# Preparing a ConvLSTM kernel's weights: maxima through TensorE, powers at once

## The chip, the cores and the metric

The kernel runs on one core of one Trainium2 chip. The metric is the device time of one execution in microseconds (us); lower is better. Engines: TensorE (PE, with PEld for its weight loads), VectorE (DVE), ScalarE (ACT), GpSimd (POOL), and SyncE (SP), which issues DMAs.

## The reference

One "metaformer" layer on x of shape (16, 128, 64, 64) in float32:

```python
x = x + conv_lstm(ln_c(x))          # ln_c: normalised over the 128 channels
t = to_tokens(x)
t = t + ffn(ln_t(t))                # ln_t: over the channels again
# conv_lstm: scan over the 64 image rows, h and c of shape (16, 128, 64)
z = conv1x3(W_is * mask, row) + b_is + conv1x3(W_ss, h) + b_ss   # 4*128 outputs, mask keeps taps 0, 1
i, f, o, g = sigmoid(z0), sigmoid(z1), sigmoid(z2), tanh(z3)
c = f * c + i * g;  h = o * tanh(c)
# ffn: Wx = t @ W.T; batch norm over all tokens; then y = sigmoid(Wx_t + y @ V.T), 4096 steps
```

The scan over 64 rows is serial, and so is the recurrence of the second part.

## The kernel before, in words

Channels lie on the 128 partitions; a row is 16 * 64 = 1024 columns in two halves of 512 (`g`). The main loop works on the 64 image rows, `t` from -3 to 66; each engine runs its own list of work for each `t`, and semaphores alone order the engines. In step `t` the statistics of row t+3, the spreading of the statistics of row t+2, the normalisation of row t+1, the gates of row t and the later stages of rows t-1 to t-3 are worked on. So three steps, -3 to -1, only fill this pipeline. A second stage, after the loop, runs the 4096-step recurrence of `ffn` in slices.

A row's way to TensorE: SP loads `xt` (transposed, for statistics) and `x`. VectorE takes the moments (L776 to L788). GpSimd raises the variances to the power -0.5 (`root`, L649). SP stores the result to `stats_scratch` and reads it back spread over all partitions into `bc` (L263, L270). GpSimd normalises (L654, L656), forms differences of neighbours (L664), ACT casts them to float16 high parts (L523, L534), and GpSimd subtracts for the low parts (L684, L687). TensorE needs high and low parts (`nlo_done`), since each product is computed as three float16 matmuls, with weights that are split likewise (`wc[0]`, `wc[1]`). Each gate is `shared` (L364, sums of taps on column pairs), a copy by ACT (L567), and `gate` (L386).

Before that the weights are prepared. ACT issues their loads. VectorE (`measure_weights`, in step -3) forms the two sums of taps X01 and H01, negates X0 and H0, and reduces each gate's largest magnitude in each partition; GpSimd reduces these five numbers over the partitions (L690, `partition_all_reduce`); VectorE (`split_weights`, in step -2) rounds the maxima down to powers of two, takes the scales and computes the low parts (L768, L771), after ACT has computed the high ones (`split_weights_hi`, L491, L492). TensorE waits for all of it once, with `weights_ready` at step 0.

Each engine runs in order. On GpSimd, `root` stands behind the normalisation and differences of the same step, and the all-reduce at the end of step -3, ahead of the first `root`. SP's reading of a row's statistics waits until the row before has been normalised, as `bc` is one buffer. `root` and `normalize` are called from `row` in GpSimd's block.

Of the kernel before, what the change touches and what calls it, by code (L numbers as in the profile page):

```python
# [28 lines left out]
I32 = mybir.dt.int32  # L29
# [31 lines left out]
PREP_MOST, PREP_SCALES = 7, 11  # L61
# [30 lines left out]
def build(nc, x_d, xt_d, wis_d, wss_d, bis_d, bss_d, wf_d, v_d, gamma_d, beta_d, out_d, force_exact=False):  # L92
# [4 lines left out]
    with ctx:  # L97
# [38 lines left out]
        peaks = carve(18)  # L136
        wf = [carve(C, F16, "extra") for _ in range(2)]
# [17 lines left out]
        most, most_all = small[:, 14:19], small[:, 26:31]  # L155
# [9 lines left out]
        z_ps = [*gate_ps, p_ps]  # L165
        moments = p_ps[:, 0:BLOCKS * 2].rearrange("c (i s) -> c i s", s=2)
# [4 lines left out]
        prep, prep_pool, split_hi = sem("prep"), sem("prep_pool"), sem("split_hi")  # L171
# [166 lines left out]
        def _(pe):  # L338
# [5 lines left out]

            def triple(k, row, hi, lo):

                return [(wc[0][:, k, row], hi), (wc[0][:, k, row], lo), (wc[1][:, k, row], hi)]
# [5 lines left out]
            def shared(r, g, k, t):  # L353

                if k == 0 and g == 0:
                    pe.wait_ge(nlo_done[1], r.count(2, 1))
# [45 lines left out]
            def ffn_half(r, half, t):  # L402
                if half == 0:
                    pe.wait_ge(nlo_done[2], r.count(1, 1))
# [9 lines left out]
            def row(r, stats1, spread1, ln1, gates, tokens, ln2, late, t):  # L414
                if t == 0:
                    pe.wait_ge(weights_ready, 1)
# [60 lines left out]
        def _(act):  # L477
            act.wait_ge(constants, 1)

# [3 lines left out]
            for dst, src in ((v_sb, v_d), (bias_is, bis_d), (bias_ss, bss_d), (gamma, gamma_d), (beta, beta_d)):  # L483
                act.dma_start(dst, src).then_inc(loaded, 16)
            nc.scalar.preload_act_table_set("sigmoid_and_others")
# [150 lines left out]
        def _(pool):  # L636

            nc.gpsimd.memset(ident, 1.0).then_inc(prep_pool, 1)
            pool.wait_ge(prep_pool, 1)
# [27 lines left out]
            def row(r, stats1, spread1, ln1, gates, tokens, ln2, late, t):  # L667
                ahead, before, two = r + 1, r + -1, r + -2
                if ln2:
# [7 lines left out]
                if spread1 or tokens:  # L677
# [10 lines left out]
                if t == -3:  # L688
                    pool.wait_ge(prep, PREP_MOST)
                    nc.gpsimd.partition_all_reduce(most_all, most, C, bass.bass_isa.ReduceOp.max).then_inc(prep_pool, 1)  # L690

# [22 lines left out]
        def _(dve):  # L714
# [16 lines left out]
            for g in range(G):  # L731
                ins = nc.vector.memset(cell[g], 0.0)
            ins.then_inc(constants, 1)

            def measure_weights():

                dve.wait_ge(w_in["is"], 16)
                step(nc.vector.tensor_tensor(raw_c[:, X01], raw_c[:, X0], raw_c[:, X1], ALU.add), prep, 1)
                step(nc.vector.tensor_scalar(raw_c[:, X0], raw_c[:, X0], -1.0, None, ALU.mult), prep, 2)
# [211 lines left out]
```

## Time and profile before

| | |
|---|---|
| runs, median of 3 | 1802.55 us (1801.6 to 1802.81) |
| profiled execution | 1801.56 us, span 1799.7 us |
| TensorE busy | 1628.5 us, 90% |
| VectorE busy | 1233.5 us, 69% |
| ScalarE busy | 1288.3 us, 72% |
| GpSimd busy | 1303.6 us, 72% |

The span lies between the first and the last instruction of the program; the execution's time is 1.9 us more. The busy shares are means over a start (to about 69 us), the row loop (to about 1535 us) and the tail, which have different limits.

### The profile page before, as it was taken

The numbers are of one execution on the slowest core, as the hardware profiler recorded it, in microseconds if no ns is written. First come the engines' busy times: TensorE is split into PE (matmuls) and PEld (weight loads), VectorE is DVE, ScalarE is ACT, GpSimd is POOL, SyncE is SP. The second block draws the span as 40 slices with busy tenths as digits, with TensorE's granted clock in tenths as the row PEclk, the third lists the DMA queues.
The fourth block names the chain that finished last, engine by engine and source line by source line (L and its number), as shares of the span: only waits on it lengthen the run. The fifth ranks groups of instructions, "written<-read, shape, count | busy, mean of one in ns | idle before, by whom it ended". The sixth has DMA issues, their size and how long they took to land.

```text
span 1799.7 us, 38244 instructions
## 1 busy us (share of the span) xinstructions
PE 1628.5 (90%) x13820; PEld 1414.9 (79%) x13820; DVE 1233.5 (69%) x4010; ACT 1288.3 (72%) x2242; POOL 1303.6 (72%) x595
## 2 busy tenths in 40 slices
PE   0799999999999999999999999999999998397760
PEld 0688888888888888888888888888888887285650
DVE  5577777777777777777777777777777766496760
ACT  1677777777777777777777777777777777296650
POOL 2788888888888888888888888888888886200100
PEclk9999999999999999999999999999999999598885
DMA  3456666666666666666666666666666654759999
GB/s 126 153 198 209 208 218 221 220 221 217 213 210 212 211 213 219 221 221 210 198 224 204 212 218 220 221 221 217 211 211 211 212 177 127 271 160 260 213 208 197
DMA packets 318270, 373.98 MB, mean 208 GB/s; under 512 B 46480, under 2 KB 268048, under 8 KB 301072
## 3 DMA queue, kind: packets, MB, share of 16 engines
q1 hardware_dynamic: 300432, 336.69, 55.2%
q0 software_dynamic: 16512, 33.55, 10.3%
q8 instruction: 105, 1.72, 0.4%
q10 hardware_dynamic: 1152, 1.45, 0.2%
q14 instruction: 69, 0.57, 0.1%
HBM read 223.75 MB, written 135.32 MB: 200 GB/s over the span
## 4 chain that ended last, share of the span: by engine, by line
PE 86%; DMA 5%; DVE 3%; POOL 1%; issue 1%; ACT 1%; ACTq 0%; DVEq 0%; POOLq 0%; SPq 0%
PE gate_ps L386 55%; PE s_ps L364 18%; PE q_ps L411 5%; PE gate_ps L444 4%; PE p_ps L399 3%; DMA out<-slices 2%; PE p_ps L444 1%; DMA wx_scratch<-slices 1%; DMA slices<-wx_scratch 1%; DVE gate_ps L878 1%; DMA slices<-stats_scratch 1%; POOL slices L649 1%; DMA slices<-w_ss 0%; ACT slices L622 0%; POOL slices L656 0%
## 5 line engine op out<-in xcount | busy, mean ns | idle before, releaser
L386 PE MATMUL gate_ps<-slices 128*128 128x256 f16 x9120 | 1112.7, 273 | 5.0 <-ACT gate_ps L567 5.0
L386 PEld LDWEIGHTS gate_ps<-slices 128*128 128x128 f16 x9120 | 893.9, 98 | 135.8 <-ACT gate_ps L567 6.8
L364 PE MATMUL s_ps<-slices 128*128 128x256 f16 x3048 | 418.3, 273 | 43.7 <-POOL slices L684 43.7
L654 POOL TENSOR_TENSOR slices<-slices 128x1024 f32<-128x1024 f32 x128 | 301.8, 2358 | 131.0 <-DMA slices<-stats_scratch 131.0
L578 ACT ACTIVATE gate_ps<-gate_ps,extra 128x512 f32<-128x512 f32 x384 | 287.5, 749 | 130.9 <-PE gate_ps L386 130.9
L364 PEld LDWEIGHTS s_ps<-slices 128*128 128x128 f16 x3048 | 299.4, 98 | 79.7 <-issue 44.5
L656 POOL TENSOR_TENSOR slices<-slices 128x1024 f32<-128x1024 f32 x128 | 302.1, 2360 | 10.0
L567 ACT COPY gate_ps<-s_ps 128x512 f32<-128x512 f32 x512 | 287.8, 562 | 4.0 <-PE s_ps L364 3.9
L649 POOL TENSOR_TENSOR slices<-slices 128x16 f32<-128x16 f32 x67 | 194.6, 2904 | 98.7 <-DVE slices L788 91.9
L804 DVE TENSOR_TENSOR gate_ps<-gate_ps,extra 128x512 f32<-128x512 f32 x128 | 89.6, 700 | 155.4 <-ACT gate_ps L578 155.4
L799 DVE TENSOR_TENSOR extra<-gate_ps,extra 128x512 f32<-128x512 f32 x128 | 88.6, 692 | 122.6 <-ACT gate_ps L578 122.5
L664 POOL TENSOR_TENSOR slices<-slices 128x1024 f32<-128x1024 f32 x64 | 150.5, 2351 | 5.0
L591 ACT ACTIVATE extra<-extra 128x512 f32<-128x512 f32 x128 | 80.7, 631 | 95.0 <-DVE extra L800 95.0
L808 DVE TENSOR_TENSOR q_ps<-gate_ps,extra 128x512 f32<-128x512 f32 x128 | 89.6, 700 | 83.5 <-ACT extra L598 83.5
L559 ACT ACTIVATE slices<-q_ps,extra 128x512 f32<-128x512 f32 x128 | 86.9, 679 | 81.6 <-PE q_ps L411 76.5
L878 DVE SCALAR_TENSOR_TENSOR gate_ps<-slices,extra,gate_ps 128x208 f32<-128x208 f32 (+1 forms) x300 | 113.4, 438 | 35.8 <-DMA slices<-wx_scratch 20.4
L687 POOL TENSOR_TENSOR slices<-slices 128x1024 f16<-128x1024 f32 x64 | 136.2, 2128 | 1.6 <-ACT slices L534 1.6
L681 POOL TENSOR_TENSOR slices<-slices 128x1024 f16<-128x1024 f32 x64 | 136.5, 2133 | 1.2 <-ACT slices L517 1.2
L707 POOL DMA_DIRECT2D out<-slices x8 | 17.0, 2243 | 160.3 <-ACT slices L622 109.6
L444 PE MATMUL gate_ps<-slices,extra 128*128 (+1 forms) x504 | 109.1, 360 | 24.7 <-ACT slices L622 23.0
L776 DVE BATCH_NORM_STATS2 slices<-p_ps 128x6 f32<-128x128 f32 x512 | 114.0, 286 | 18.8 <-PE p_ps L399 18.8
L411 PE MATMUL q_ps<-slices,extra 128*128 128x512 f16 x384 | 106.4, 387 | 19.3 <-POOL slices L681 16.4
(90 smaller groups left out, 1921.2 us busy)
## 6 DMA issues: line engine op xcount, KB each, us to landing
slices<-stats_scratch SPq DMA_DIRECT2D x128, 1024.0 KB, 5.3
slices<-xt SPq DMA_DIRECT2D x64, 512.0 KB, 7.6
slices<-x SPq DMA_DIRECT2D x64, 512.0 KB, 3.7
out<-slices SPq DMA_DIRECT2D x64, 512.0 KB, 4.9
x_scratch<-slices SPq DMA_DIRECT2D x64, 512.0 KB, 5.8
wx_scratch<-slices SPq DMA_DIRECT2D x128, 256.0 KB, 4.6
out<-slices POOLq DMA_DIRECT2D x8, 4096.0 KB, 45.4
slices<-wx_scratch SPq DMA_DIRECT2D x4, 4096.0 KB, 13.0
```

Of the source, the lines that this page charges most:

```text
L364: last = nc.tensor.matmul(s_ps[k % 2][:, 0:HALF].rearrange("c (j b) -> c j b", b=GB), w, v, start=(n == 0), stop=(n == len(parts) - 1))
L386: last = nc.tensor.matmul(pairs(gate_ps[k][:, :], q), w, v, start=False, stop=(n == len(steps) - 1), skip_group_check=True)
L411: last = nc.tensor.matmul(q_ps[:, :], w, v, start=(n == 0), stop=(n == len(parts) - 1))
L444: nc.tensor.matmul(by_row(z_ps[q][:, 0:y.shape[1] * B]), v_sb, y, start=True, stop=True).then_inc(vy_done[q], 1)
L567: nc.scalar.copy(gate_ps[k][:, :].rearrange("c (j q b) -> c j q b", q=2, b=GB), pairs).then_inc(copy_done, 1)
L578: nc.scalar.activation(gate_ps[k][:, :], gate_ps[k][:, :], ACT.Sigmoid, bias=bias[:, b:b + 1], scale=unscale[:, b:b + 1]).then_inc(done, 1)
L649: nc.gpsimd.tensor_tensor(token[r.p][:, :, 0, :], var[r.p], halves, ALU.pow).then_inc(rs_done, 1)
L654: nc.gpsimd.tensor_tensor(normed[ln], shape(src), shape(bc[ln][:, 1, :]), ALU.subtract).then_inc(centred[ln], 1)
L656: nc.gpsimd.tensor_tensor(normed[ln], normed[ln], shape(bc[ln][:, 0, :]), ALU.mult).then_inc(normed_done[ln], 1)
L664: nc.gpsimd.tensor_tensor(diffs.rearrange("c (g n) -> c g n", g=G), padded[:, :, GB:], padded[:, :, 0:N], ALU.subtract).then_inc(diff_done, 1)
L681: nc.gpsimd.tensor_tensor(yn[1], normed[2], yn[0], ALU.subtract).then_inc(nlo_done[2], 1)
L687: nc.gpsimd.tensor_tensor(xd[ahead.p][1], diffs, xd[ahead.p][0], ALU.subtract).then_inc(nlo_done[1], 1)
```

## The change

The preparation of the weights is rewritten, in six parts.

1. ACT issues its eight loads at once, and waits for `constants` after them.
2. VectorE takes the maxima of the loaded taps alone (X0, X1, and H0 to H2); the factor 2 in `common_scales` bounds the sums. The sums and negations (`combine_taps`) come later, in step -2.
3. The maxima over the partitions: TensorE transposes the five columns to 5 partitions of 128 (`largest_over_channels`), VectorE reduces them and rounds, puts them on the diagonal of a 5x5 tile, and a matmul with ones brings them to all partitions. The GpSimd all-reduce is gone.
4. GpSimd's powers of steps -2 and -1 stand ahead of the normalisation of the same step.
5. Each gate's low part counts up `weights_ready`; TensorE waits for gate k's own count at its first use, and for the fifth in `ffn_half`.
6. `ones_f` is set at the start; semaphores and step counts follow.

```diff
-PREP_MOST, PREP_SCALES = 7, 11
+PREP_MOST, PREP_SCALES = 3, 13
...
+        most_t, most_all = s_ps[0][0:5, 0:C], s_ps[1][:, 0:5]
...
+            def largest_over_channels():
+
+                pe.wait_ge(prep, PREP_MOST)
+                nc.tensor.transpose(most_t, most, ident).then_inc(prep_pe, 1)
+                pe.wait_ge(prep, PREP_MOST + 4)
+                nc.tensor.matmul(most_all, ones_f[0:5, :], peak_diag, start=True, stop=True).then_inc(prep_pe, 1)
...
             def shared(r, g, k, t):
 
+                if t == 0 and g == 0:
+                    pe.wait_ge(weights_ready, k + 1)
                 if k == 0 and g == 0:
                     pe.wait_ge(nlo_done[1], r.count(2, 1))
...
             def ffn_half(r, half, t):
                 if half == 0:
+                    if t == 0:
+                        pe.wait_ge(weights_ready, 5)
...
+                if t == -2:
+                    largest_over_channels()
                 if t == 0:
-                    pe.wait_ge(weights_ready, 1)
                     for k in range(2):
                         shared(r, 0, k, t)
...
         def _(act):
-            act.wait_ge(constants, 1)
-
             for dst, src, done in ((raw_c[:, X0:X1 + 1], wis_d, w_in["is"]), (raw_c[:, H0:H2 + 1], wss_d, w_in["ss"]),
                                    (raw_f, wf_d, w_in["f"])):
                 act.dma_start(dst, src).then_inc(done, 16)
             for dst, src in ((v_sb, v_d), (bias_is, bis_d), (bias_ss, bss_d), (gamma, gamma_d), (beta, beta_d)):
                 act.dma_start(dst, src).then_inc(loaded, 16)
+            act.wait_ge(constants, 1)
             nc.scalar.preload_act_table_set("sigmoid_and_others")
...
             def row(r, stats1, spread1, ln1, gates, tokens, ln2, late, t):
                 ahead, before, two = r + 1, r + -1, r + -2
+                if t < 0 and spread1:
+                    root(r, spread1, tokens)
                 if ln2:
                     normalize(two, 2, x1[two.p])
                 if ln1:
...
                         pool.wait_ge(nlo_done[1], ahead.count(2))
                     normalize(ahead, 1, x_ring[ahead.slot])
                     differences(ahead)
-                if spread1 or tokens:
+                if t >= 0 and (spread1 or tokens):
                     root(r, spread1, tokens)
...
-                if t == -3:
-                    pool.wait_ge(prep, PREP_MOST)
-                    nc.gpsimd.partition_all_reduce(most_all, most, C, bass.bass_isa.ReduceOp.max).then_inc(prep_pool, 1)
...
+            nc.vector.memset(ones_f, 1.0)
             ins.then_inc(constants, 1)
...
             def measure_weights():
 
-                dve.wait_ge(w_in["is"], 16)
-                step(nc.vector.tensor_tensor(raw_c[:, X01], raw_c[:, X0], raw_c[:, X1], ALU.add), prep, 1)
-                step(nc.vector.tensor_scalar(raw_c[:, X0], raw_c[:, X0], -1.0, None, ALU.mult), prep, 2)
-                dve.wait_ge(w_in["ss"], 16)
-                step(nc.vector.tensor_tensor(raw_c[:, H01], raw_c[:, H0], raw_c[:, H1], ALU.add), prep, 3)
-                step(nc.vector.tensor_scalar(raw_c[:, H0], raw_c[:, H0], -1.0, None, ALU.mult), prep, 4)
-                for n, (first, last) in enumerate(((X0, H0), (H0, MATRICES))):
+                for n, (name, first, last) in enumerate((("is", X0, X01), ("ss", H0, H01))):
                     by_gate = raw_c[:, first:last].rearrange("c k g o -> c g k o")
+                    dve.wait_ge(w_in[name], 16)
                     nc.vector.tensor_reduce(peaks[:, 4 * n:4 * n + 4], by_gate, AX.XY, ALU.max)
                     nc.vector.tensor_reduce(peaks[:, 9 + 4 * n:13 + 4 * n], by_gate, AX.XY, ALU.min, negate=True)
                 dve.wait_ge(w_in["f"], 16)
                 nc.vector.tensor_reduce(peaks[:, 8:9], raw_f, AX.X, ALU.max)
-                step(nc.vector.tensor_reduce(peaks[:, 17:18], raw_f, AX.X, ALU.min, negate=True), prep, 5)
-                step(nc.vector.tensor_tensor(peaks[:, 0:9], peaks[:, 0:9], peaks[:, 9:18], ALU.max), prep, 6)
+                step(nc.vector.tensor_reduce(peaks[:, 17:18], raw_f, AX.X, ALU.min, negate=True), prep, 1)
+                step(nc.vector.tensor_tensor(peaks[:, 0:9], peaks[:, 0:9], peaks[:, 9:18], ALU.max), prep, 2)
                 nc.vector.tensor_tensor(most[:, 0:4], peaks[:, 0:4], peaks[:, 4:8], ALU.max)
-                nc.vector.tensor_scalar(most[:, 4:5], peaks[:, 8:9], 2.0 ** -60, None, ALU.max).then_inc(prep, 1)
+                nc.vector.tensor_copy(most[:, 4:5], peaks[:, 8:9]).then_inc(prep, 1)
+
+            def common_scales():
+
+                dve.wait_ge(prep_pe, 1)
+                step(nc.vector.tensor_reduce(peak[0], most_t, AX.X, ALU.max), prep, PREP_MOST + 1)
+                step(nc.vector.tensor_scalar(peak[1], peak[0], 2.0, 2.0 ** -60, ALU.mult, ALU.max), prep, PREP_MOST + 2)
+                step(nc.vector.tensor_scalar(peak[2].bitcast(I32), peak[1].bitcast(I32), 0x7F800000, None,
+                                             ALU.bitwise_and), prep, PREP_MOST + 3)
+                nc.vector.tensor_scalar(peak_diag, ident[0:5, 0:5], peak[2], None, ALU.mult).then_inc(prep, 1)
+
+            def combine_taps():
+
+                for n, (first, second, total) in enumerate(((X0, X1, X01), (H0, H1, H01))):
+                    step(nc.vector.tensor_tensor(raw_c[:, total], raw_c[:, first], raw_c[:, second], ALU.add), prep,
+                         PREP_MOST + 5 + 2 * n)
+                    nc.vector.tensor_scalar(raw_c[:, first], raw_c[:, first], -1.0, None, ALU.mult).then_inc(prep, 1)
 
             def split_weights():
 
                 dve.wait_ge(loaded, 16 * 5)
                 nc.vector.tensor_tensor(bias, bias_is, bias_ss, ALU.add)
-                dve.wait_ge(prep_pool, 2)
-                step(nc.vector.tensor_scalar(most_all, most_all, 2.0 ** -60, None, ALU.max), prep, PREP_MOST + 1)
-                step(nc.vector.tensor_scalar(most_all.bitcast(I32), most_all.bitcast(I32), 0x7F800000, None,
-                                             ALU.bitwise_and), prep, PREP_MOST + 2)
-                step(nc.vector.reciprocal(rescale, most_all), prep, PREP_MOST + 3)
+                dve.wait_ge(prep_pe, 2)
+                step(nc.vector.reciprocal(rescale, most_all), prep, PREP_MOST + 9)
                 nc.vector.tensor_scalar(rescale, rescale, WEIGHT_SCALE, None, ALU.mult).then_inc(prep, 1)
                 nc.vector.tensor_scalar(unscale, most_all, 1.0 / (WEIGHT_SCALE * OPERAND_SCALE), None, ALU.mult)
                 dve.wait_ge(prep, PREP_SCALES)
                 for n, g in enumerate(GATE_ROWS):
                     dve.wait_ge(split_hi, n + 1)
                     nc.vector.scalar_tensor_tensor(wc[1][:, :, g], raw_c[:, :, g], rescale[:, g:g + 1], wc[0][:, :, g],
-                                                   ALU.mult, ALU.subtract)
+                                                   ALU.mult, ALU.subtract).then_inc(weights_ready, 1)
                 dve.wait_ge(split_hi, 5)
                 nc.vector.scalar_tensor_tensor(wf[1], raw_f, rescale[:, 4:5], wf[0], ALU.mult,
                                                ALU.subtract).then_inc(weights_ready, 1)
...
                 if t == -2:
+                    common_scales()
+                    combine_taps()
                     split_weights()
```

```order
L640 AFFINE_SELECT extra<-extra 128x128 [waits prep_pool]
L690 ISA
L690 ISA extra<-extra 128x5 [waits prep,constants]
L649 ISA
L649 TENSOR_TENSOR slices<-slices 128x2x8 [waits var1]
L654 TENSOR_TENSOR slices<-slices 128x2x512 [waits bc_in1,x_in0]
L656 TENSOR_TENSOR slices<-slices 128x2x512 [waits centred1]
L664 TENSOR_TENSOR slices<-slices 128x1024 [waits normed1]
L649 TENSOR_TENSOR slices<-slices 128x2x8 [waits var1]
L684 TENSOR_TENSOR slices<-slices 128x512 [waits nhi1]
L687 TENSOR_TENSOR slices<-slices 128x1024 [waits nhi1]
L654 TENSOR_TENSOR slices<-slices 128x2x512 [waits bc_in1,nlo1,x_in1]
```

After (`L664` is the power now, `L669` to `L679` the normalisation and differences, `L701`, `L704` the low parts):

```order
L655 AFFINE_SELECT extra<-extra 128x128 [waits ident_one]
L664 TENSOR_TENSOR slices<-slices 128x2x8 [waits var1,constants]
L664 TENSOR_TENSOR slices<-slices 128x2x8 [waits var1]
L669 TENSOR_TENSOR slices<-slices 128x2x512 [waits bc_in1,x_in0]
L671 TENSOR_TENSOR slices<-slices 128x2x512 [waits centred1]
L679 TENSOR_TENSOR slices<-slices 128x1024 [waits normed1]
L701 TENSOR_TENSOR slices<-slices 128x512 [waits nhi1]
L704 TENSOR_TENSOR slices<-slices 128x1024 [waits nhi1]
L669 TENSOR_TENSOR slices<-slices 128x2x512 [waits bc_in1,nlo1,x_in1]
```

The all-reduce and the requests around it are gone, and both powers stand ahead of row 0's normalisation; the second was between its differences and its low parts.

On VectorE, step -2, from the end of row 1's statistics to the weights' low parts. Before (`L757` is the bias, `L768` and `L771` the low parts):

```order
L788 TENSOR_SCALAR slices<-p_ps 128x8
L757 TENSOR_TENSOR extra<-extra 128x4 [waits loaded]
L759 TENSOR_SCALAR extra<-extra 128x5 [waits prep_pool]
L760 TENSOR_SCALAR extra<-extra 128x5 [waits prep]
L762 RECIPROCAL extra<-extra 128x5 [waits prep]
L763 TENSOR_SCALAR extra<-extra 128x5 [waits prep]
L764 TENSOR_SCALAR extra<-extra 128x5
L768 SCALAR_TENSOR_TENSOR slices<-slices,extra 128x7x128 [waits split_hi,prep]
L768 SCALAR_TENSOR_TENSOR slices<-slices,extra 128x7x128 [waits split_hi] x3
L771 SCALAR_TENSOR_TENSOR extra<-slices,extra 128x128 [waits split_hi]
```

After (`L766` to `L770` are `common_scales`, `L775` and `L777` `combine_taps`, `L790` the low parts):

```order
L810 TENSOR_SCALAR slices<-p_ps 128x8
L766 TENSOR_REDUCE slices<-s_ps 5x1 [waits prep_pe]
L767 TENSOR_SCALAR slices<-slices 5x1 [waits prep]
L768 TENSOR_SCALAR slices<-slices 5x1 [waits prep]
L770 TENSOR_SCALAR slices<-extra,slices 5x5 [waits prep]
L775 TENSOR_TENSOR slices<-slices 128x512
L777 TENSOR_SCALAR slices<-slices 128x512 [waits prep]
L775 TENSOR_TENSOR slices<-slices 128x512
L777 TENSOR_SCALAR slices<-slices 128x512 [waits prep]
L782 TENSOR_TENSOR extra<-extra 128x4 [waits loaded]
L784 RECIPROCAL extra<-s_ps 128x5 [waits prep_pe]
L785 TENSOR_SCALAR extra<-extra 128x5 [waits prep]
```

The wait for GpSimd is replaced by two for TensorE, and the two sums and two negations stand between them.

## Rows read from the trace of the kernel before

**Rows 1.** The page, part 4: the chain by engine.

```profile
PE 86%; DMA 5%; DVE 3%; POOL 1%; issue 1%; ACT 1%; ACTq 0%; DVEq 0%; POOLq 0%; SPq 0%
```

**Rows 2.** Windows: busy us and instructions of each engine, granted clock, DMA.

```profile
58.00:61.40 3.40, 0.32 (x3) 0.04 (x1) 0.57 (x2) 2.26 (x4) 3.32 (x2) 1.00 0.00 0
61.40:68.20 6.80, 5.50 (x26) 3.57 (x27) 5.97 (x26) 6.32 (x10) 6.17 (x4) 0.50 0.20 70
...
200.00:223.20 23.20, 23.20 (x209) 20.33 (x207) 16.75 (x58) 17.94 (x30) 20.00 (x11) 1.00 0.64 214
```

**Rows 3.** Chain of waits through the start: start us, us, what held it.

```profile
4.11 6.42 DMA slices<-w_ss
...
10.63 0.70 DVE slices L741
...
11.81 1.75 DVE slices L745
13.57 1.66 DVE slices L746
15.23 2.19 DVE slices L745
...
19.61 0.19 DVE slices L748
...
20.46 1.55 DVE slices L776 x8
...
22.98 4.82 issue
```

**Rows 4.** The same chain, further on.

```profile
32.88 4.94 DMA slices<-stats_scratch
...
37.95 2.35 POOL slices L654
...
45.13 2.87 POOL slices L649
...
49.84 4.27 DMA slices<-stats_scratch
...
54.27 2.36 POOL slices L654
...
59.09 0.03 ACT slices L523
...
59.61 0.62 ACT extra L591
...
64.80 1.46 PE gate_ps L386 x6
```

**Rows 5.** Timeline: start us, us, engine, line, tiles, count, idle before.

```profile
1.30 0.30 POOL L640 TENSOR_SCALAR_AFFINE_SELECT extra<-extra 128x128 f32<-128x128 f32 x1 [0.29 <-POOL extra L638]
...
6.90 0.15 DVE L788 TENSOR_SCALAR slices<-p_ps 128x8 f32<-128x8 f32 x1
...
20.70 0.39 POOL L690 PARTITION_ALL_REDUCE extra<-extra  x1 [19.10 <-DVE extra L752]
...
23.79 3.84 ACT L491 ACTIVATE slices<-slices,extra 128x896 f16<-128x896 f32 x4 [14.49 <-DVE extra L763]
...
27.80 3.23 POOL L649 TENSOR_TENSOR slices<-slices 128x16 f32<-128x16 f32 x1 [6.70 <-issue]
29.20 0.34 DVE L771 SCALAR_TENSOR_TENSOR extra<-slices,extra 128x128 f16<-128x128 f32 x1
...
49.25 1.44 PE L364 MATMUL s_ps<-slices 128*128 128x256 f16 x6 [43.65 <-POOL slices L684]
...
57.39 0.69 DVE L800 TENSOR_TENSOR extra<-gate_ps,extra 128x512 f32<-128x512 f32 x1
```

**Rows 6.** DMA issued before 1.0: KB, us to landing; a window beside it.

```profile
slices<-xt SPq DMA_DIRECT2D x1, 512.0 KB, 3.6
...
3.00:4.00 1.00, 0.29 (x1) 0.13 (x2) 0.60 (x2) 0.00 (x0) 0.00 (x0) 1.00 1.01 414
```

More of the change, by code:

```diff
@@ L136, in build @@
         peaks = carve(18)
+        peak = [carve(2)[0:5, 0:1] for _ in range(3)]
+        peak_diag = carve(6)[0:5, 0:5]
         wf = [carve(C, F16, "extra") for _ in range(2)]
@@ L154, in build @@
         gamma, beta = small[:, 12:13], small[:, 13:14]
-        most, most_all = small[:, 14:19], small[:, 26:31]
+        most = small[:, 14:19]
         unscale, rescale = small[:, 38:43], small[:, 44:49]
@@ L170, in build @@
         loaded, constants, ident_ready, weights_ready = sem("loaded"), sem("constants"), sem("ident"), sem("weights_ready")
-        prep, prep_pool, split_hi = sem("prep"), sem("prep_pool"), sem("split_hi")
+        prep, prep_pe, split_hi, ident_one = (
+            sem(s) for s in ("prep", "prep_pe", "split_hi", "ident_one"))
         x_in = [sem(f"x_in{p}") for p in range(PERIOD)]
@@ L636, in _ @@
         def _(pool):
-            nc.gpsimd.memset(ident, 1.0).then_inc(prep_pool, 1)
-            pool.wait_ge(prep_pool, 1)
+            nc.gpsimd.memset(ident, 1.0).then_inc(ident_one, 1)
+            pool.wait_ge(ident_one, 1)
             nc.gpsimd.affine_select(ident, ident, [[-1, C]], channel_multiplier=1, compare_op=ALU.is_equal,
```

## The prediction

> **What bounds the kernel now.** I read the page first. The chain that ended last is 86% TensorE [rows 1], so time can only be won where TensorE is not the bound. Next, the windows. A row of the main loop lasts 23.2 us and TensorE is busy for all of it at full clock [rows 2]; before the loop it waits. The third view is the timeline: the first real matmul starts at 49.25, after 43.65 us of waiting for GpSimd (L364) [rows 5]. Whatever brings this point and the next two rows forward is gained for good, since all 64 rows and the tail stand behind them.
>
> The fourth view is the chain of waits through the start. It goes: the w_ss load until 10.53; VectorE's weight preparation until 20.46; statistics of row 1 until 22.98; 4.82 us of "issue" [rows 3]; GpSimd's power of row 0; the store of its result (32.88 - 31.03 = 1.85); its spreading (4.94); GpSimd's normalisation from 37.95; its power of row 1 at 45.13; then TensorE [rows 4, 5]. The statistics of row 0 had been ready at 7.05 (6.90 + 0.15, VectorE L788) and waited until 27.80 for GpSimd, which stood at the all-reduce of the maxima (20.70) and then idle 6.70 us [rows 5]. So the start is a queue on GpSimd behind work that belongs to the weights.
>
> **The change, part by part.** All times are of the profiled execution, 1801.56 us with a span of 1799.7; the median of the runs is 1802.55, 1.0 more.
>
> *Earlier weight loads.* ACT's eight DMAs no longer wait for the constants and go out with SP's first ones. The xt load of row 0 then shares the DMA engines. Alone it landed in 3.6 us, and one queue by itself moved 414 GB/s between 3 and 4 us [rows 6], so the engines were full. 512 KB more ahead of it is 0.524 MB / 414 GB/s = 1.27 us. The bounds are 0 and +1.3; I take +1.3, because the rate leaves nothing to share. Row 0's statistics are then ready at 8.3 instead of 7.05. The Trainium skill, "DMA: Bandwidth & Descriptors", section "Queues, rings and completion order", says that each DMA engine takes packets from its queues in turn; by that rule xt gets half the rate and the +1.3 holds. A strict order of issue would make it 0. The w_ss load took 6.42 us from 4.11 [rows 3]; from about 1.3 it lands near 8 to 9, before it is read at 10.5, so the wait for it until 10.53 goes.
>
> *Maxima over the loaded taps.* The two sums and negations leave the front (about 1.18 us a pair, 11.81 - 10.63). Reductions of 1536 elements take 1.75 and 1.66, one of 2048 takes 2.19 [rows 3]: 0.53 for each 512. The new ones are two of 1024 (1.13 each) and two of 1536 (3.41 together), 5.7; what follows them was 20.46 - 19.61 = 0.85. From 8.3 this ends at 14.8. Row 1's statistics take 22.98 - 20.46 = 2.52 and are ready at 17.3.
>
> *GpSimd.* The all-reduce goes, and both powers now stand ahead of the first normalisation. Power of row 0: 8.3 + 3.23 = 11.6, store 1.85 to 13.4, spread 4.94 to 18.3 [rows 4, 5]. Power of row 1: waits until 17.3, 2.9 us, ends 20.2. The later of the two frees the normalisation: 20.3 instead of 37.95, 17.6 earlier. Its three passes last 7.18 (45.13 - 37.95) and end at 27.5; the power of row 1 (2.87) no longer follows; 1.25 us of L684 and start remain (49.25 - 45.13 - 2.87). TensorE starts at **28.8, 20.5 earlier**.
>
 If that rule holds for the first power of the new kernel too, we have rival B.
>
> *Scales by TensorE.* One transpose and one tiny matmul stand on an idle TensorE. On VectorE: four small operations, 0.8 (the six from 22.98 to 23.79, L757 to L764, took 0.81; the new ones wait for one another more), then the two sums and negations, 2.36, which hide the matmul, then 0.6 for bias and scales: 17.3 + 0.8 + 2.4 + 0.6 = 21.1. ACT's splitting started at 23.79 and ended 4.14 later, VectorE's at 29.54 (29.20 + 0.34), 5.75 later [rows 5]. New: 25.2 and 26.9. This chain lies beside GpSimd's and ends 1.9 us before TensorE can start, so it costs nothing. ACT's cast of row 0 needs the normalised values at 25.1 and finds ACT free at 25.2; its result is wanted at 27.5. If the cover went (xt on time, scales 2 us late), the first matmul would slip by what is over. Gates that wait only for their own weights are worth 0 with all weights there at 26.9; with the cover gone they would hide up to 3.4 of it.
>
> *Row 1.* Its power ended at 48.0 and now ends at 20.2. Its spread has to wait until row 0 is normalised (same buffer), 25.1, and lands 4.27 to 4.94 later, at 29.4 to 30.0. GpSimd is done with row 0 at 27.5 + 1.15 + 2.13 = 30.8 and starts row 1 at once: 30.8 against 54.27, **23.5 earlier**.
>
> *Row 0 on TensorE.* The cell was ready at 58.08 (57.39 + 0.69), but ACT stood at the cast for row 1 (59.09) and took the cell only at 59.61 [rows 4, 5]. New: the cell at 58.1 - 20.5 = 37.6, row 1 normalised (two passes, 59.06 - 54.27 = 4.8) at 35.6, so that ACT has the cast behind it when the cell comes; the cell goes at 37.65. The second half of row 0 is thus 22.0 earlier, 1.5 more than its first. That is later than what GpSimd allows (23.5), so row 0's own chain sets the entry into the loop: **22.0**.
>
> *TensorE's clock.* It stood at half (1.2 GHz) from 61.40 to 68.20, after 3.4 us in which TensorE was busy for 0.32 [rows 2]. The new gap is about 1.9. If the clock stays at full (2.4 GHz), the groups of the second half (64.80 on, 1.46 for six matmuls [rows 4]) shrink towards half, and all of it can give at most the 1.5 that is left to 23.5. Bounds 0 and -1.5; I take 0, as the gap stays.
>
> *Contention.* GpSimd's first power took 3.23 beside VectorE's splitting, the next 2.87 alone [rows 4, 5]. Now the normalisation from 20.3 runs beside the splitting (22 to 27). Bounds 0 and +2 (half of its 4.3 us exposed); I take 0, the row's 0.36 being the nearest.
>
> Sum: 1801.56 - 22.0 = 1779.6; on the scale of the median **1780.5**.
>
> **Rivals.**
> A, the forecast: 19.5 to 24.8 gained, 1777.7 to 1783. The low end is xt not delayed (-1.3) and the clock kept (-1.5); the high end is contention and a late spread. Chance 0.77.
> B, the first power still pays 6.7: it ends at 18.2, the spread lands at 24.9 instead of the 20.3 counted, everything is 4.6 later: gain 17.4, **1785.1**. For it: the 6.70 us row. Against it: the 0.29 us at the affine_select. Chance 0.15.
> C, the gain doesn't reach the end, because a GpSimd-bound loop gives it back: within 3.6 us of before, **1802**. Against it: in the windows GpSimd is busy for 20.0 of 23.2 and TensorE for 23.20. Chance 0.03.
> D, slower: the changed start leaves TensorE at half clock in the loop. The place is any row of the loop, the price is up to 23.2 us for a row computed at 1.2 GHz, since TensorE is busy for all of a row. It decides from 22 us on, one whole row; with one and a quarter rows the time is 1780.5 + 29 = **1809.5**. For it: the 6.8 us at half clock in row 0. Against it: full clock in every loop window, and a start with a shorter gap than before. Chance 0.02.
> What is left, 0.03, is a gain of another size with the same sign.
>
> **How the numbers follow.** Faster by over 0.2% (3.6 us, about what a measurement can tell from no change): A, B and the rest, 0.95. Same 0.03, slower 0.02. The range of 8 in 10: from 1777.5, below A's low end, to 1786, which takes in B.
>
> **What would show it.** xt's landing (4.9 to 5.7 in place of 4.4); VectorE's maxima done near 14.8; GpSimd's first power at 8.3 with no idle "issue" before it and its second at 17.3; the first normalisation near 20.3; TensorE's L377 near 28.8; row 1's normalisation near 30.8 with no wait for the spread; ACT's cast of row 1 without a wait; loop rows still 23.2 us. I am wrong if the first power starts near 15 (B), if ACT's splitting ends later than GpSimd's differences, or if the span between TensorE's first matmul and the end differs from before by more than the 1.5 us counted for row 0.

## The result, and the profile after

The changed kernel took 1782.83 us (median of 4, 1782.27 to 1783.65), the kernel before 1802.07 beside it (1800.86 to 1802.81): a ratio of 0.9895, 95% interval 0.988 to 0.9909, 19.2 us less. The forecast was 1780.5, so 22 of gain; the time lies in the range. Measured a second time (under the experiments) the same kernel had 17.7 us less than the kernel before, so differences of about 1.5 us between kernels that were not measured together say little. The profiled execution took 1783.65, its span is 1781.9 against 1799.7, so 17.8 less.

The page's chain, which answers to [rows 1], and a window of the loop, which answers to [rows 2] (busy us and instructions of TensorE, its weight loads, VectorE, ScalarE, GpSimd; then granted clock and DMA):

```profile
PE 87%; DMA 4%; DVE 4%; ACT 1%; issue 1%; POOL 0%; ACTq 0%; DVEq 0%; POOLq 0%; SPq 0%
```

```profile
182.00:205.20 23.20, 23.20 (x209) 20.30 (x208) 16.75 (x58) 17.94 (x30) 20.01 (x10) 1.00 0.65 214
```

The loop is what it was: TensorE busy for 23.20 of 23.20. The gain stands in the start alone. Its chain of waits, in the form of [rows 3, 4] (start, us, what held it):

```profile
0.81 5.05 DMA slices<-xt
...
8.49 1.12 DVE slices L754
...
14.91 1.55 DVE slices L798 x8
...
20.54 2.21 DVE extra L785
...
23.93 3.05 DVE slices L790 x2
...
29.16 4.96 DVE slices L790 x2
34.11 2.36 DVE extra L793
36.48 1.55 DVE slices L798 x8
...
38.99 0.62 DVE gate_ps L816
```

GpSimd and the statistics' DMAs, which made up the middle of the old chain, are gone from it. The first part is as priced: the xt load ends at 5.86, reductions of 1024 elements take 1.12, the maxima end at 14.91 (14.8 was forecast). From 20.54 on the chain is, but for ACT's first high part, on VectorE, and its operations there are long: a scaling of 128x5 numbers for 2.21 us (L785), low parts of the weights (L790, L793) until 36.48, where 26.9 was forecast, and behind them the statistics of row 2 and the first product of row 0's gates at 38.99.

The timeline shows why, in the form of [rows 5]:

```profile
8.64 2.94 POOL L664 TENSOR_TENSOR slices<-slices 128x16 f32<-128x16 f32 x1 [7.26 <-DVE slices L810]
...
17.50 2.91 POOL L664 TENSOR_TENSOR slices<-slices 128x16 f32<-128x16 f32 x1 [5.91 <-DVE slices L810]
...
18.13 0.67 DVE L775 TENSOR_TENSOR slices<-slices 128x512 f32<-128x512 f32 x1
...
18.84 0.43 DVE L777 TENSOR_SCALAR slices<-slices 128x512 f32<-128x512 f32 x1
...
20.37 2.34 POOL L669 TENSOR_TENSOR slices<-slices 128x1024 f32<-128x1024 f32 x1
...
20.54 2.20 DVE L785 TENSOR_SCALAR extra<-extra 128x5 f32<-128x5 f32 x1
...
23.93 10.18 DVE L790 SCALAR_TENSOR_TENSOR slices<-slices,extra 128x896 f16<-128x896 f32 x4 [1.13 <-ACT slices L506]
25.21 3.07 POOL L679 TENSOR_TENSOR slices<-slices 128x1024 f32<-128x1024 f32 x1
...
28.25 1.99 POOL L701 TENSOR_TENSOR slices<-slices 128x512 f16<-128x512 f32 x1
...
30.20 2.96 POOL L704 TENSOR_TENSOR slices<-slices 128x1024 f16<-128x1024 f32 x1
...
30.39 1.44 PE L377 MATMUL s_ps<-slices 128*128 128x256 f16 x6 [11.54 <-POOL slices L701]
...
33.30 3.02 POOL L669 TENSOR_TENSOR slices<-slices 128x1024 f32<-128x1024 f32 x1
...
41.15 0.63 ACT L606 ACTIVATE extra<-extra 128x512 f32<-128x512 f32 x1 [1.51 <-DVE extra L822]
```

GpSimd's first power starts at 8.64 with no "issue" ahead of it, the second at 17.50, the normalisation at 20.37 (20.3 was forecast). Then compare the ends of operations that ran side by side. L785 starts at 20.54 and ends at 22.74, GpSimd's L669 beside it at 22.71. The four low parts take 10.18. In the kernel before the same four took 4.34:

```profile
24.94 4.34 DVE L768 SCALAR_TENSOR_TENSOR slices<-slices,extra 128x896 f16<-128x896 f32 x4 [1.11 <-ACT slices L491]
```

GpSimd pays as well: L679 3.07 for 2.34, L701 1.99 for 1.15, L704 2.96 for 2.13. Each seems to wait until the other's instruction is over. That is a guess from rows; the experiments test it.

### The profile page after: what moved, and what is told of

The parts are those of the page before. It is cut to its first block, busy times and chain, and to the rows that moved or that the text cites. A ratio compares the mean times of both kernels' runs of the same rounds, so it can differ in the third digit from the quotient of the medians.

```text
span 1781.9 us, 38247 instructions
## 1 busy us (share of the span) xinstructions
PE 1629.2 (91%) x13823; PEld 1414.8 (79%) x13823; DVE 1241.3 (70%) x4013; ACT 1288.2 (72%) x2242; POOL 1306.6 (73%) x594
## 3 DMA queue, kind: packets, MB, share of 16 engines
q10 hardware_dynamic: 1152, 1.45, 0.2%
## 4 chain that ended last, share of the span: by engine, by line
PE 87%; DMA 4%; DVE 4%; ACT 1%; issue 1%; POOL 0%; ACTq 0%; DVEq 0%; POOLq 0%; SPq 0%
PE gate_ps L399 56%; PE s_ps L377 19%; PE q_ps L426 5%; PE gate_ps L460 4%; PE p_ps L412 3%; DMA out<-slices 2%; PE p_ps L460 1%; DMA wx_scratch<-slices 1%; DVE gate_ps L902 1%; DMA slices<-wx_scratch 1%; DVE slices L790 0%; DVE slices L798 0%; ACT slices L637 0%; DMA slices<-xt 0%; DVE extra L889 0%
## 5 line engine op out<-in xcount | busy, mean ns | idle before, releaser
L669 POOL TENSOR_TENSOR slices<-slices 128x1024 f32<-128x1024 f32 x128 | 302.6, 2364 | 113.3 <-DMA slices<-stats_scratch 113.2
L664 POOL TENSOR_TENSOR slices<-slices 128x16 f32<-128x16 f32 x67 | 194.4, 2902 | 112.4 <-DVE slices L810 112.4
L679 POOL TENSOR_TENSOR slices<-slices 128x1024 f32<-128x1024 f32 x64 | 151.3, 2364 | 5.0
L606 ACT ACTIVATE extra<-extra 128x512 f32<-128x512 f32 x128 | 80.8, 631 | 96.5 <-DVE extra L822 96.5
L704 POOL TENSOR_TENSOR slices<-slices 128x1024 f16<-128x1024 f32 x64 | 137.1, 2143 | 3.4 <-ACT slices L549 3.4
L798 DVE BATCH_NORM_STATS2 slices<-p_ps 128x6 f32<-128x128 f32 x512 | 114.0, 285 | 19.0 <-PE p_ps L412 18.9
```

What stands on the lines that cost most here:

```text
L664: nc.gpsimd.tensor_tensor(token[r.p][:, :, 0, :], var[r.p], halves, ALU.pow).then_inc(rs_done, 1)
L669: nc.gpsimd.tensor_tensor(normed[ln], shape(src), shape(bc[ln][:, 1, :]), ALU.subtract).then_inc(centred[ln], 1)
L679: nc.gpsimd.tensor_tensor(diffs.rearrange("c (g n) -> c g n", g=G), padded[:, :, GB:], padded[:, :, 0:N], ALU.subtract).then_inc(diff_done, 1)
L704: nc.gpsimd.tensor_tensor(xd[ahead.p][1], diffs, xd[ahead.p][0], ALU.subtract).then_inc(nlo_done[1], 1)
```

## The experiments

Theory 1: VectorE operations with two inputs in SBUF (and scalings from SBUF to SBUF) and GpSimd's passes hold one another up, an instruction at a time. Theory 2, the rival: the low parts are slow for another reason in their new place, DMA traffic above all. Each kernel is the changed one with one edit, unless several are named. The experiments were measured in three groups, each with the kernel before beside it (1803.9, 1802.28 or 1802.23 us); experiments with the same time of before were measured together. "Less than before" is the difference within a group. The changed kernel itself has 19.2 and 17.7 us less, spans of 1781.9 and 1782.6.

**Take the neighbour away.** GpSimd waits for the low parts.

```diff
+                    if t == -1:
+                        pool.wait_ge(weights_ready, 5)
                     normalize(ahead, 1, x_ring[ahead.slot])
```

> The changed kernel, in which GpSimd starts the normalisation of row 0 only when all five low parts of the weights are done. Theory 1 (a VectorE operation with two inputs in SBUF and a streaming GpSimd operation wait for each other's end): the scaling before ACT's splitting takes 0.17 us instead of 2.20, the four low parts 1.1 each (4.3 together, not 10.2), the fifth 0.34, GpSimd's passes 2.34, 2.34, 2.34, 1.15, 2.13 again. The low parts end near 26.6, TensorE's first gate matmul near 35, the span is 1784 to 1786. Theory 2 (the low parts are slow by themselves in their new place, through DMA traffic or their data): they take about 10 us again, TensorE starts after 39 and the span is over 1789.

Measured: 1787.52 us (before: 1803.9), span 1785.1. Groups of VectorE from 20.5 to 37 (busy us, mean ns), and two rows of its timeline:

```profile
L792 DVE SCALAR_TENSOR_TENSOR slices<-slices,extra 128x896 f16<-128x896 f32 x4 | 4.3, 1148 | 1.1 <-ACT slices L506 1.1
...
L795 DVE SCALAR_TENSOR_TENSOR extra<-slices,extra 128x128 f16<-128x128 f32 x1 | 0.3, 347 | 0.0
...
L787 DVE TENSOR_SCALAR extra<-extra 128x5 f32<-128x5 f32 x1 | 0.2, 173 | 0.0
```

```profile
26.92 2.35 POOL L669 TENSOR_TENSOR slices<-slices 128x1024 f32<-128x1024 f32 x1 [6.23 <-DVE extra L795]
...
35.36 1.01 PE L377 MATMUL s_ps<-slices 128*128 128x256 f16 x4 [16.23 <-POOL slices L703]
```

The scaling is back at 0.17, the low parts at 1.15 each, GpSimd's passes at 2.35, and TensorE starts at 35.36: theory 1 to the numbers. The time is worse (16.4 us less than before), since the wait costs more than the collision.

**Take the shared resource away.** GpSimd and all DMAs stay; TensorE copies the high parts to PSUM, so that VectorE reads one input from SBUF. The diff is cut to its core, with two comments added. What it leaves out: VectorE casts the identity to float16, and ACT waits for the low parts once before it writes into the PSUM that they read.

```diff
+            def move_hi():
+                for n, g in enumerate(GATE_ROWS):
+                    pe.wait_ge(split_hi, n + 1)
+                    if n >= 2:
+                        pe.wait_ge(weights_ready, n - 1)
+                    for j, (first, last) in enumerate(HI):       # HI = ((0, 4), (4, 7))
+                        ins = nc.tensor.matmul(hi_view(n, j), ident16, wc[0][:, first:last, g], start=True, stop=True)
+                    ins.then_inc(hi_moved, 1)
...
-                    dve.wait_ge(split_hi, n + 1)
-                    nc.vector.scalar_tensor_tensor(wc[1][:, :, g], raw_c[:, :, g], rescale[:, g:g + 1], wc[0][:, :, g],
-                                                   ALU.mult, ALU.subtract).then_inc(weights_ready, 1)
+                    dve.wait_ge(hi_moved, n + 1)
+                    for j, (first, last) in enumerate(HI):       # hi_view(n, j) lies in PSUM
+                        ins = nc.vector.scalar_tensor_tensor(wc[1][:, first:last, g], raw_c[:, first:last, g],
+                                                             rescale[:, g:g + 1], hi_view(n, j), ALU.mult, ALU.subtract)
+                    ins.then_inc(weights_ready, 1)
```

> The changed kernel, in which TensorE copies the four gates' high parts into PSUM (a matmul with a float16 identity), so that VectorE's low parts read one input from SBUF and one from PSUM; GpSimd and all DMAs are as they were. Theory 1 (two SBUF inputs are what collides): eight halves of the low parts take some 0.6 us each, 4.8 together, GpSimd's passes beside them 2.34 us and less than 1.2; only the scaling before (2.2) and the fifth low part still wait. TensorE starts at 28.9 to 29.5, the span is 1778 to 1780. Theory 2 (DMA traffic or the place): the low parts still take over 8 us together and the span stays at 1781 to 1783.

Measured: 1781.53 us (before: 1803.9; ratio 0.9873, 0.9857 to 0.989), span 1780.1. Timeline:

```profile
20.74 2.09 DVE L807 TENSOR_SCALAR extra<-extra 128x5 f32<-128x5 f32 x1
...
25.32 2.36 POOL L700 TENSOR_TENSOR slices<-slices 128x1024 f32<-128x1024 f32 x1
...
25.68 1.79 DVE L813 SCALAR_TENSOR_TENSOR slices<-slices,extra,gate_ps 128x384 f16<-128x384 f32 x3
...
27.63 1.15 POOL L722 TENSOR_TENSOR slices<-slices 128x512 f16<-128x512 f32 x1
...
28.93 1.44 PE L395 MATMUL s_ps<-slices 128*128 128x256 f16 x6 [0.41 <-POOL slices L722]
29.75 1.35 DVE L817 SCALAR_TENSOR_TENSOR extra<-slices,extra 128x128 f16<-128x128 f32 x1
```

Beside GpSimd's L700 (2.36 again) and L722 (1.15 again) the low parts run at their own pace, 1.79 for three halves; the two operations that still read only SBUF, L807 (2.09) and L817 (1.35 for 0.34), still wait. All low parts of the gates together lie between 25.01 and 29.83. The place in time and the DMAs are as they were, so theory 2 falls. TensorE starts at 28.93; the prediction, which had left the collision out, said 28.8. The cell of row 0 is ready at 38.15 instead of 41.12.

**Is it worth something in the whole?** Both kernels again, measured together.

> The changed kernel once more, on the same chip as the next two, to set a gain of about 2 us apart from the spread between runs. Both theories: 0.9885 to 0.990 of before, TensorE's first gate matmul at 30.4.

> The kernel with the high parts in PSUM once more. Theory 1 (the collision cost about 2 us of the whole): 1.5 to 3 us under the changed kernel of this call. Theory 2 (what was seen at the start is given back in the loop): within 1 us of it.

Measured, before at 1802.23: changed 1784.53 (1782.81 to 1784.68), high parts in PSUM 1780.55 (1779.88 to 1781.95). That is 4.0 less, with ranges that don't touch; the spans differ by 4.0 too (1782.6, 1778.6). Against the first executions of the two, which were not measured together, it is 1.8 of span (1781.9, 1780.1) and 3.1 of gain (22.4 against 19.2). So the collision costs 2 to 4 us of the gain, and the version without it beats both kernels: 0.9882 of before (0.9866 to 0.9899). The changed kernel's own 17.7 us is a ratio of 0.990, the upper end of what was expected, with TensorE's first gate matmul at 30.24.

**Gates that wait for their own weights.** Undone:

```diff
                 if t == 0 and g == 0:
-                    pe.wait_ge(weights_ready, k + 1)
+                    pe.wait_ge(weights_ready, 5)
```

> The changed kernel with one wait for all five low parts ahead of TensorE's first gate, as before. Theory 1 (VectorE, slowed by GpSimd, finishes the low parts only at 36.5): the first gate matmul slips from 30.4 to 36.5 and the span grows by 3 to 5 us, 1785 to 1787. Theory 0, of the prediction (all weights are ready before TensorE can start, the gates' own waits are worth nothing): no difference, 1781 to 1783.

Measured: 1787.10 us (before: 1803.9), 16.8 less than before where the changed kernel has 17.7 to 19.2; span 1784.7, 2.1 to 2.8 more than the changed one's two.

```profile
36.88 1.46 PE L377 MATMUL s_ps<-slices 128*128 128x256 f16 x6 [17.66 <-DVE extra L793]
```

The first matmul waits for VectorE's last low part, 6.5 us more. The whole loses less, a little under the 3 to 5 expected, as VectorE comes to the first product of the gates only at 38.99 in the changed kernel and at 41.83 here, 2.8 later. This part of the change, priced at 0, is worth some 1 to 3 us, because the collision makes the weights late.

**The early loads.** Undone (ACT waits for `constants` ahead of its DMAs again).

> The changed kernel with ACT's eight loads behind the wait for the constants again. xt lands at 4.4 instead of 5.9, so the statistics of row 0 are ready at 7.0; the w_ss load lands near 10.5 and holds the maxima by about 1.2 us, so they are ready near 14.5. Theory a (early loads trade xt for w_ss): the chain is within 0.5 us and the span 1781 to 1783. Theory b (early loads are a gain of their own): over 1 us slower, 1783.5 or more.

Measured: 1784.12 us (before: 1802.28), 18.2 less than before; span 1781.3 against 1781.9 and 1782.6. No difference that can be told: what xt loses to the weights (1.45 us at the first power, 8.64 against 7.19), the w_ss load gives back; the second power starts at 17.44 against 17.50.

**The order of the powers.** Undone (`root` behind the differences in every step).

> The changed kernel with GpSimd's powers behind the normalisation and differences of their step again. Row 0 is normalised from 18.4 instead of 20.4, but the power of row 1 (2.9 us) then stands ahead of its low parts: TensorE starts near 31 to 32, row 1's statistics are spread only near 35, and the span grows by 1 to 2 us, 1783 to 1784. Rival (the order is worth nothing, since VectorE's low parts decide): 1781 to 1782.

Measured: 1785.12 us (before: 1802.28), 17.2 less than before; span 1783.1. Timeline:

```profile
18.04 2.77 POOL L669 TENSOR_TENSOR slices<-slices 128x1024 f32<-128x1024 f32 x1 [6.65 <-DMA slices<-stats_scratch]
...
18.64 2.45 DVE L775 TENSOR_SCALAR slices<-slices 128x512 f32<-128x512 f32 x1
...
21.01 2.83 DVE L773 TENSOR_TENSOR slices<-slices 128x512 f32<-128x512 f32 x1
...
23.87 2.45 DVE L775 TENSOR_SCALAR slices<-slices 128x512 f32<-128x512 f32 x1
```

The span is as expected, the way there isn't. TensorE starts at 33.40, not at 31 to 32. The normalisation comes 2.3 us sooner, at 18.04, and meets the negations and sums of taps (L775 2.45 for 0.43, L773 2.83 for 0.68). The scales are ready only at 26.7, ACT splits the weights until 30.9 and casts row 0 after that, and GpSimd's low part of row 0 waits for the cast until 31.47. The weights' low parts then run beside the power of row 1 and take 4.34 again. By gain the order is worth 0.5 to 2 us and by span 0.5 to 1.2, no more than the changed kernel's two measurements differ by; what the traces show for certain is only where the collision falls.

**TensorE instead of GpSimd for the maxima.** Undone alone (the core of the edit; the functions for TensorE and the 5x5 diagonal go with it).

```diff
+                if t == -3:
+                    pool.wait_ge(prep, PREP_MOST)
+                    nc.gpsimd.partition_all_reduce(most_all, most, C, bass.bass_isa.ReduceOp.max).then_inc(prep_pe, 1)
```

> The changed kernel with the maxima over the partitions by GpSimd's all-reduce at the end of step -3, in place of TensorE. Theory L (the return to the library of ordinary operations costs 6.7 us, and only there): the all-reduce runs at about 15.0, the first power starts 6.7 us after it at 22, row 0 is normalised from 32, TensorE starts near 40, the span is 1788 to 1791. Rival (the 6.7 us are the first power's own, whatever stands before it, and the changed kernel hides them): the first power starts at 15.5, TensorE near 34, the span is 1783 to 1785.

Measured: 1793.26 us (before: 1802.28; ratio 0.9952), span 1789.6.

```profile
14.87 0.39 POOL L697 PARTITION_ALL_REDUCE extra<-extra  x1 [13.27 <-DVE extra L754]
21.95 6.39 POOL L654 TENSOR_TENSOR slices<-slices 128x16 f32<-128x16 f32 x2 [6.69 <-issue]
31.42 2.34 POOL L659 TENSOR_TENSOR slices<-slices 128x1024 f32<-128x1024 f32 x1 [3.08 <-DMA slices<-stats_scratch]
```

The 6.69 us of "issue" are back, behind the all-reduce. This is theory L, and this part is worth 7.0 to 7.7 us of span and 8.7 to 10.2 by gain (9.0 less than before), the largest share. In this kernel the normalisation comes so late that the four low parts take 4.34: the collision is part of the price of the earlier start.

**One collision less, upstream.** The factor of the scales goes into the 5x5 diagonal, so that L785 is gone.

```diff
-                nc.vector.tensor_scalar(peak_diag, ident[0:5, 0:5], peak[2], None, ALU.mult).then_inc(prep, 1)
+                nc.vector.tensor_scalar(peak_diag, ident[0:5, 0:5], peak[2], 1.0 / WEIGHT_SCALE, ALU.mult,
+                                        ALU.mult).then_inc(prep, 1)
```

> The changed kernel with the factor of the scales folded into the 5x5 diagonal: the scaling with an SBUF input that took 2.20 us is gone, the low parts still have two SBUF inputs. Theory 1: ACT starts splitting at 20.6 instead of 22.8, the low parts begin 2.2 us sooner but still alternate with GpSimd's passes, 9 to 11 us in all; they end 2 us sooner, TensorE starts up to 1 us sooner, the span is 1779.5 to 1781.5. If the low parts fall below 6 us together, theory 1 has the wrong operation.

Measured: 1783.82 us (before: 1802.28), span 1782.6: nothing gained, a miss. ACT did start at 20.45, but the low parts then met one more of GpSimd's passes:

```profile
20.28 2.36 POOL L669 TENSOR_TENSOR slices<-slices 128x1024 f32<-128x1024 f32 x1
20.33 0.12 DVE L786 TENSOR_SCALAR extra<-s_ps 128x5 f32<-128x5 f32 x1
...
22.71 3.07 POOL L671 TENSOR_TENSOR slices<-slices 128x1024 f32<-128x1024 f32 x1
...
25.86 3.07 POOL L679 TENSOR_TENSOR slices<-slices 128x1024 f32<-128x1024 f32 x1
...
31.03 1.44 PE L377 MATMUL s_ps<-slices 128*128 128x256 f16 x6 [12.27 <-POOL slices L701]
```

TensorE starts at 31.03, 0.64 later than in the changed kernel. A stall had kept two long streams apart. The first two rows show one thing more: a scaling of the same 128x5 numbers whose input lies in PSUM takes 0.12 us inside GpSimd's pass, where the one from SBUF (L785 of the changed kernel) took 2.20.

**All that together, and one more.** High parts in PSUM, folded scale, statistics of row 2 ahead of the low parts:

> The high parts in PSUM, the factor of the scales folded into the 5x5 diagonal (so that the scaling of 2.20 us is gone), and VectorE's statistics of row 2 ahead of the low parts. Theory 1: nothing of VectorE's is left beside GpSimd's normalisation but single reads, ACT starts splitting near 20.6, TensorE starts at 28.9, the cell of row 0 is ready near 37.8 and the span is 1777 to 1779. Theory 2: no gain over the changed kernel beyond 1 us, 1781 to 1782.

Measured: 1780.98 us (before: 1803.9), span 1781.0, TensorE from 29.10, the cell at 38.60: no better than PSUM alone (1781.53, 28.93, 38.15), another miss. Once the gates' low parts no longer collide, freeing VectorE gains nothing here. In addition, statistics of row 1 between two reductions:

```diff
+                    if n == 1:
+                        between()        # own_stats of row 1
                     nc.vector.tensor_reduce(peaks[:, 9 + 4 * n:13 + 4 * n], by_gate, AX.XY, ALU.min, negate=True)
```

> High parts in PSUM, folded scale, statistics of row 2 ahead of the low parts, and in addition VectorE's statistics of row 1 between two reductions of the weights, as soon as xt has landed. Theory G (with the collision gone GpSimd's chain of power, spread and normalisation is the bound, not VectorE): the second power ends near 18, the first normalisation starts at 18.4 instead of 20.6, TensorE starts 0.5 to 2 us sooner than 29.1 and the span is 0.5 to 1.5 us under the 1781.0 of the version without it. Rival (VectorE and ACT, busy with the weights, are the bound): the first normalisation starts sooner, TensorE does not, and the span stays at 1780.5 to 1781.5.

Measured: 1784.49 us (before: 1802.23), span 1781.7; 3.9 above the PSUM version that was measured with it. A miss of both theories in TensorE's start:

```profile
18.21 2.34 POOL L690 TENSOR_TENSOR slices<-slices 128x1024 f32<-128x1024 f32 x1 [0.40 <-DMA slices<-stats_scratch]
...
18.61 1.96 DVE L794 TENSOR_SCALAR slices<-extra,slices 5x5 f32<-5x5 f32 x1
...
21.20 2.45 DVE L802 TENSOR_SCALAR slices<-slices 128x512 f32<-128x512 f32 x1
...
27.07 3.84 ACT L525 ACTIVATE slices<-slices,extra 128x896 f16<-128x896 f32 x4 [20.76 <-DVE extra L809]
...
31.78 1.15 POOL L722 TENSOR_TENSOR slices<-slices 128x512 f16<-128x512 f32 x1 [5.94 <-ACT slices L557]
...
33.08 1.44 PE L395 MATMUL s_ps<-slices 128*128 128x256 f16 x6
```

GpSimd's chain is 2.4 us sooner, as meant (18.21 for 20.59), and so meets the diagonal (L794, 1.96 for 0.22), a negation and a sum. ACT starts splitting at 27.07 instead of 20.90, GpSimd waits for ACT's cast until 31.78, and TensorE starts at 33.08.

## Why the prediction was right, and where not

- **The bound, the place, the sign**: right. All of the gain is ahead of the loop, and the loop kept its 23.2 us per row at full clock (granted 1.00), so rivals C and D are out.
- **xt +1.3, maxima at 14.8, row 1's statistics at 17.3**: 5.86 for the landing (+1.45), 14.9, 17.4. The w_ss load landed 8.0 us after its issue at 1.25, so at 9.3 and not before 9, still ahead of its use at 10.7.
- **GpSimd**: powers at 8.64 and 17.50 (8.3, 17.3), normalisation at 20.37 (20.3). Rival B is out: no loading ahead of the first power, and the row of the all-reduce experiment puts the 6.7 us behind an all-reduce.
- **Contention, the term that was mis-sized.** Bounds 0 and +2, taken 0, by the power's 3.23 against 2.87 as the nearest row. Measured: scaling +2.03, low parts +5.8, the fifth +2.1, GpSimd +0.7 to +0.8 in each of four passes. TensorE started at 30.39, not 28.8, and the cell of row 0 was ready at 41.12, not 37.6. The cell thus came 3.5 us late, more than the upper bound of 2. In the whole the collision is 2 to 4 us by the comparisons with the PSUM version, which has 21.7 to 22.4 us of gain where 22 was forecast. The chosen row was the wrong neighbour. Beside a power of 16 elements a sum of two SBUF inputs runs at full pace (18.13, 0.67), beside a pass of 1024 it doesn't (2.83 for 0.67, with the powers behind). The power takes 2.91 us for 16 elements and a pass 2.34 for 1024, so reading can't be most of the power's time; that this is why it blocks nobody is my inference, no run shows it.
- **The scales chain "ends 1.9 us before TensorE can start, so it costs nothing"**: wrong by the same term. It ended at 36.48 and held back the statistics of row 2 and the gates behind them. The prediction named what a lost cover costs for ACT's cast only, not what stands behind the low parts on VectorE's own queue.
- **Gates' own waits worth 0, up to 3.4 if the cover goes**: some 1 to 3, the second case.
- **Row 1 23.5 earlier, row 0's second half 22.0**: 33.30 for 54.27 is 21.0; the step that the second half waits for, ACT's L606 at 41.15 for 59.61, is 18.5. Row 0's chain did set the entry, as was said. From TensorE's first matmul to the end it is 1751.5 us for 1750.5: 1.1 longer, where 1.5 shorter was forecast. That is the rest of the sum: 18.9 us at the first matmul, less 1.1, is the 17.8 of span.
- **Clock, taken 0**: right for the changed kernel, but not a fixed price. The granted clock in row 0's second half, first in the changed kernel, then in the first execution of the PSUM version, then in its second:

```profile
43.50:50.20 6.70, 4.97 (x25) 3.18 (x24) 6.21 (x25) 6.00 (x10) 3.78 (x3) 0.50 0.51 188
```

```profile
42.20:48.90 6.70, 5.52 (x26) 3.81 (x27) 5.61 (x24) 5.31 (x9) 3.07 (x3) 0.50 0.69 235
```

```profile
43.60:46.80 3.20, 3.03 (x15) 2.17 (x16) 3.12 (x21) 3.14 (x6) 2.04 (x1) 0.50 0.95 343
47.00:50.30 3.30, 3.30 (x32) 2.95 (x31) 1.93 (x3) 1.87 (x4) 2.57 (x2) 1.00 0.34 134
```

The changed kernel has 6.7 us at 1.2 GHz, as many as before (6.8), and so has the first PSUM execution; the second has half of that. The two PSUM spans differ by 1.5 us, 0.8 of it already where TensorE starts on row 0's tokens (53.95, 53.15). So of the 4.0 us between the kernels measured together some is the clock; with half clock for 6.7 us in both it was 1.8 (and 2.5 against the changed kernel's second execution).

That the time lies within the forecast's own 1783, by 0.2 us, is owed to the width of that range: the sum had priced the collision at 0, and its cost at the entry was above the stated bound.

A rule that I had not weighed bears on the mis-sized term. The Trainium skill, "SBUF — State Buffer", section "Who interferes with whom", says that a VectorE instruction with two SBUF inputs contends with a GpSimd instruction that reads SBUF, that `tensor_scalar` in a 2-port mode does too, and that the second to issue is fully blocked until the first is over. The traces agree in L785's end with L669's (22.74, 22.71), in the statistics, which take 1.55 beside a pass (36.48) and without one (14.91), in the scaling from PSUM inside a pass (0.12), and in both sides' losses. They differ in one point, and the measurement decides: a power that lasts 2.91 us didn't block a sum of two SBUF inputs inside it (0.67) nor a scaling (0.43 at 18.84).

## What to carry to other kernels

Before work is moved beside other work, list which operations of VectorE read two inputs from SBUF, or scale from SBUF to SBUF, and which of GpSimd's stream through SBUF. In these traces they did not run at full pace side by side, and each VectorE instruction paid up to nearly one whole pass (at most 2.2 us, beside passes of 2.34). Take that price from a row in which the same kinds of instruction meet, not from the nearest one in time; if no row shows it, take the number of such VectorE operations times a pass as the upper bound. An idle TensorE can put one operand into PSUM, which took the gates' low parts out of the collision. Moving either side in time only chose whom it hit, in three experiments, or cost more than it gave back, in the one in which GpSimd waits.

## What I had not expected of the hardware

- A scaling of 5 numbers in each partition takes 0.17 us or 2.20, by what GpSimd does (2.34 of streaming), while one from PSUM takes 0.12 inside such a pass.
- GpSimd's passes pay too, 3.07 for 2.34 and 1.99 for 1.15: once both queues are full, the two engines seem to take turns, one instruction each, from 25.2 to 36.5 (the four low parts take 2.03 to 3.23 each, alone 1.15). Five operations that need 4.7 us alone ended 9.6 us later than priced.
- The all-reduce itself takes 0.39 us in the trace, the way back from it 6.7 (21.95 - 15.26), in both kernels that have it.
